# A row norm moved into the experts' loop, and scatter columns spread over four stages

**Profiler page.** One profiled execution on the slowest core, in us unless ns is written; L12 is line 12 of the kernel. 1 busy time (PEld: TensorE's weight loads), 2 busy tenths in 40 slices (PEclk: granted clock), 3 DMA queues, 4 the chain that ended last, 5 costly groups with the idle time before them and its releaser, 6 DMA issues. The chain is left out here.

```text
span 6529.9 us, 97132 instructions
## 1 busy us (share of the span) xinstructions
PE 4404.4 (67%) x18795; PEld 2961.2 (45%) x18795; DVE 3644.6 (56%) x7986; ACT 2029.4 (31%) x6928; POOL 3674.9 (56%) x3568
## 2 busy tenths in 40 slices
PE   5799955888888765991556665675565556417990
PEld 2455524666655554660344444354443344315660
DVE  8799975888888864335444444323444444530005
ACT  2488842777777750220000000130000000002221
POOL 0677776777777732673777777205777776020004
PEclk8999977898899976995776667787678767658995
DMA  3000004444544464114333333203333334333113
GB/s 106 1 1 1 1 27 111 121 120 121 120 120 120 119 83 137 52 40 152 102 102 103 102 103 102 38 23 92 102 102 103 103 103 83 106 124 99 53 59 124
DMA packets 451146, 567.92 MB, mean 87 GB/s; under 512 B 199029, under 2 KB 346613, under 8 KB 450829
## 3 DMA queue, kind: packets, MB, share of 16 engines
q0 software_dynamic: 154144, 359.82, 21.6%
q1 hardware_dynamic: 245889, 155.79, 8.6%
q10 hardware_dynamic: 51052, 51.61, 2.3%
HBM read 474.21 MB, written 99.17 MB: 88 GB/s over the span
## 5 line engine op out<-in xcount | busy, mean ns | idle before, releaser
L933 POOL DMA_INDIRECT conv_sent<-t_x,conv_few x1664 | 1624.8, 976 | 656.5 <-issue 465.4
L1690 PE MATMUL conv_sum<-conv_sent,conv_oh 128*128 128x256 f32 x3328 | 1261.8, 545 | 1033.5 <-DMA conv_sent<-t_x,conv_few 682.7
L1690 PEld LDWEIGHTS conv_sum<-conv_sent,conv_oh 128*128 128x128 f32 x3328 | 863.7, 272 | 1431.1 <-DVE acc_conv L1709 972.8
L1709 DVE TENSOR_TENSOR acc_conv<-acc_conv,conv_sum 128x256 f32 x1664 | 701.2, 421 | 1188.8 <-PE conv_sum L1690 823.8
L1021 POOL DMA_INDIRECT attend_rows<-t_h,attend_few x880 | 923.8, 1050 | 343.8 <-issue 268.7
L1121 ACT ACTIVATE attend_wr<-attend_rows,attend_wr 128x64 f32<-128x64 f32 x3520 | 863.3, 333 | 3.6
L947 ACT COPY conv_few<-idx_d 128x4 int32 (+1 forms) x416 | 80.5, 193 | 2079.0 <-DMA conv_sent<-t_x,conv_few 2079.0
L293 POOL DMA_INDIRECT slots_dst<-sort_few x481 | 599.5, 1246 | 164.8 <-issue 135.3
L1081 PE MATMUL attend_ps_sum<-attend_wr,attend_oh 128*128 128x260 f32 x1760 | 555.1, 446 | 103.2 <-DVE acc_heads L1227 103.1
L654 PE MATMUL sort_acc<-sort_masks,sort_l 128*128 128x440 f16 x3128 | 614.1, 348 | 5.2
L1152 DVE TENSOR_REDUCE attend_pmax<-attend_ps_max 128x4 f32<-128x1024 f32 x440 | 536.7, 1220 | 5.8 <-PE attend_ps_max L1058 3.6
(11 more groups left out here) (480 smaller groups left out, 6205.5 us busy)
## 6 DMA issues: line engine op xcount, KB each, us to landing
attend_line<-locals SPq DMA_DIRECT2D x110, 256.0 KB, 3.5
conv_sent<-t_x,conv_few POOLq DMA_INDIRECT x1664, 2.8
experts_w<-in_L_ffn_w_dram SPq DMA_DIRECT2D x16, 1024.0 KB, 10.1
attend_rows<-t_h,attend_few POOLq DMA_INDIRECT x880
slots_in<-zeros SPq DMA_DIRECT2D x1, 8192.0 KB
experts_x<-slots_in SPq DMA_DIRECT2D x8, 1024.0 KB, 6.0
slots_dst<-sort_few POOLq DMA_INDIRECT x481
slots_out<-experts_y POOLq DMA_DIRECT2D x8, 896.0 KB, 10.5
```

The costliest lines, as they stand in the source:

```text
L933: pool.indirect_dma_start(out=ring[:, QUAD * h + k, :], out_offset=None, in_=table[:, :], in_offset=bass.IndirectOffsetOnAxis(ap=few[:, h, ...
L1690: pe.matmul(ps_sum[:, QUAD * (k % 2) + m, 0:D], oh[:, QUAD * k + m, :], sent[:, QUAD * k + m, :], start=True, stop=True).then_inc(scattere ...
L1709: dve.tensor_tensor(here, here, ps_sum[:, QUAD * (k % 2) + m, 0:D], ALU.add).then_inc(added, 1)
```

**Old kernel.**

| what | us |
|---|---|
| median of the runs | 6514.9 |
| the profiled execution | 6531.5 |
| its span | 6529.9 |
| VectorE / GpSimd busy in it | 3644.6 / 3674.9 |
| last scatter column of the sort starts | 964.4 |
| last VectorE operation of the sort ends | 931.6 |
| first operation of the heads | 974.5 |
| two roots of the heads one after the other | 1066.72, 1080.41 |
| first operation of the stage behind attention | 2430.6 |
| its last two roots | 2509.30, 2522.55 |
| its last operation (column sums) | 2533.6 |
| first evacuation of the experts' group 0 / 1 / 2 | 2603.2 / 2656.1 / 2709.1 |
| last VectorE operation of the experts ends | 2958.5 |
| first / last VectorE operation of the preparation | 2963.0 / 3056.6 |
| first VectorE operation of the convolution | 3062.9 |

**Computes.**

```python
def _layernorm(x, eps=1e-05):
    m = jnp.mean(x, axis=-1, keepdims=True); v = jnp.var(x, axis=-1, keepdims=True)
    return (x - m) / jnp.sqrt(v + eps)

edge_index = jnp.stack([src, dst])
x = x + gat(_layernorm(x), edge_index, W, a_l, a_r)          # attention over the edges, 4 heads of 64
x = x + experts0(_layernorm(x), Wr, br, W1, b1, W2, b2, gamma, beta)   # 2 of 8 experts, chosen once
x = x + gcn(_layernorm(x), edge_index, W1, g1, b1, W2, g2, b2)         # two graph convolutions
x = x + experts1(_layernorm(x), ...)                         # 1 of 8 experts for each row

# experts0, for its one batch: the two chosen experts, their outputs weighted, then
out = layer_norm(out + x) * gamma + beta
# in gcn, for both convolutions:
dis = where(deg > 0, deg ** -0.5, 0); norm = dis[row] * dis[col]
h = segment_sum((x @ W.T)[row] * norm[:, None], col)
```

**Change tried.** The preparation stage is gone. Its row norm, the product with `dis` and the copy stand in the experts' loop on VectorE, on the rows still in SBUF; their stores go over the sync queue, and the read-back of the scattered table and its unpacking stand in the last group. `beta` is added to the residual ahead of the evacuations in place of behind the norm. The columns are now 476 in the sort (34 batches of 14, before 37 of 13), 49 in the heads (7 for each group, before 9), 49 in the stage behind attention (7 for each group, new) and 208 in the experts (16 batches of 13, before 14 of 17). The stage behind attention is unrolled; VectorE takes the next group's division and residual between the statistics and the rescaling of a group, and `x1` and `xn` have three buffers. In the heads the loads of the first two groups start without a wait, and the stores go from the scalar to the sync queue. The row norm is split into `statistics` and `rescale`.

```diff
-BATCH = 17
-LATER = 2 * GROUPS
+BATCH = 13
+LATER = 2 * GROUPS + 2
 BOTH = (TILES + 1) // 2
 MIDDLE = 14
 LOW_BITS, ONE, SECOND = 11, 4, 4096
-MIDST = 9
-EACH = 13
-FIRST = (EC - LATER * BATCH - MIDST * GROUPS) // EACH
-assert FIRST * EACH + MIDST * GROUPS + LATER * BATCH == EC
+MIDST, LASTS = 7, 7
+EACH = 14
+FIRST = (EC - LATER * BATCH - (MIDST + LASTS) * GROUPS) // EACH
+assert FIRST * EACH + (MIDST + LASTS) * GROUPS + LATER * BATCH == EC
...
+def rescale(dve, sem, rooted, g, x, out, mean, rstd, done):
+
+
     dve.wait_ge(rooted, g + 1)
     for k in range(UNROLL):
         last = dve.tensor_scalar(out[:, k, :], x[:, k, :], mean[:, k:k + 1], rstd[:, k:k + 1], ALU.subtract,
                                  ALU.mult)
-    step(last)
-    assert n[0] == LN_STEPS
+    last.then_inc(sem, 1)
+    dve.wait_ge(sem, done + LN_STEPS)
+
+
+def normalise(dve, sem, rooted, g, x, out, st, mean, rstd, var, done=0):
+
+
+    statistics(dve, sem, x, st, mean, var, done)
+    rescale(dve, sem, rooted, g, x, out, mean, rstd, done)
...
+            for g in range(2):
+                sp.dma_start(x[:, g, :, :], rows(c.x0, g, D)).then_inc(xin[g], 16)
+            for g in range(GROUPS):
+                s = g % 2
+                if g + 2 < GROUPS:
+                    sp.wait_ge(normed, g + 1)
+                    sp.dma_start(x[:, s, :, :], rows(c.x0, g + 2, D)).then_inc(xin[s], 16)
+                sp.wait_ge(pieced, g + 1)
+                sp.dma_start(rows(c.t_h, g, TW), ht[:, s, :, :]).then_inc(stored[s], 16)
...
+                root(pool, c, lnstep, rooted, passed, g, ln[2], ln[3])
+                pool.wait_ge(sent[s], 16 * LASTS * j)
+                pool.tensor_copy(few[:, s, :, :].rearrange("p b w -> p w b"),
+                                 c.trio[:, :, bass.ds(FIRST * EACH + GROUPS * MIDST + g * LASTS, LASTS)]).then_inc(copied, 1)
+                pool.wait_ge(copied, g + 1)
+                pool.sem_inc(passed, 1)
+                for n in range(LASTS):
+                    pool.indirect_dma_start(out=c.slots_dst[:, :], in_=few[:, s, n, 1:3], in_offset=None,
+                                            out_offset=bass.IndirectOffsetOnAxis(ap=few[:, s, n, 0:1], axis=0)
+                                            ).then_inc(sent[s], 16)
+            groups(pool, body)
...
+            combine_rows(0)
+            statistics(dve, lnstep, x1[:, 0], ln[0], ln[1], ln[3], 0)
+            for g in range(GROUPS):
+                q = g % 3
+                if g + 1 < GROUPS:
+                    combine_rows(g + 1)
+                if g >= 3:
+                    dve.wait_ge(used, g - 2)
+                rescale(dve, lnstep, rooted, g, x1[:, q], xn[:, q], ln[1], ln[2], g * LN_STEPS)
                 dve.sem_inc(normed, 1)
-            groups(dve, body)
+                if g + 1 < GROUPS:
+                    statistics(dve, lnstep, x1[:, (g + 1) % 3], ln[0], ln[1], ln[3], (g + 1) * LN_STEPS)
...
+                sp.wait_ge(normed2, g + 1)
+                sp.dma_start(rows(c.t_x, g, D), xs[:, :, :]).then_inc(stored2, 16)
+                sp.dma_start(rows(c.xn2, g, D), xn2[:, :, :]).then_inc(stored2, 16)
...
+            sp.wait_ge(all_sent, 1)
+            sp.dma_start(back[:, :, :], c.slots_dst[0:P * TD, :].rearrange("(p t) w -> p t w", p=P)).then_inc(returned, 16)
...
+            for k in range(2):
+                scatter(k, k, k + 1)
+            pool.wait_ge(step2, 1)
+            pool.tensor_tensor(c.dis[:, :], c.deg[:, :], c.neghalf[:, 0:1].broadcast_to([P, TILES]), ALU.pow).then_inc(powd, 1)
+
+            for g in range(GROUPS):
                 for k in range(2):
+                    pool.wait_ge(sent[k], (g + 1) * (16 * BATCH))
+                    scatter(k, 2 * g + 2 + k, 2 * g + 3 + k)
+                if g == GROUPS - 1:
+                    for k in range(2):
+                        pool.wait_ge(sent[k], (GROUPS + 1) * (16 * BATCH))
+                    pool.sem_inc(all_sent, 1)
                 root(pool, c, lnstep, rooted, passed, g, ln[2], ln[3])
+                root(pool, c, lnstep2, rooted2, passed, g, ln2[2], ln2[3])
...
+            def unpack():
+                dve.wait_ge(returned, 16)
+                dve.tensor_scalar(c.idx_d[:, 0:TD], back[:, :, 0], -1.0, float(ZROW), ALU.mult, ALU.add).then_inc(unpacked, 1)
+                dve.tensor_scalar(c.loc_d[:, :], back[:, :, 1], -1.0, None, ALU.add).then_inc(unpacked, 1)
+                dve.tensor_scalar(c.idx_d[:, TD:TD + RING], back[:, 0:RING, 0], 0.0, None, ALU.mult).then_inc(unpacked, 1)
+
             def body(g, s, j):
                 dve.wait_ge(xin[s], 32 * j + 32)
                 at = base + g * (UNROLL + 4)
+                dve.tensor_tensor(xr[:, s], xr[:, s], wide(bet), ALU.add).then_inc(step, 1)
+                dve.wait_ge(step, at + 1)
                 for k in range(UNROLL):
                     dve.wait_ge(mixed, g * UNROLL + k + 2)
                     dve.tensor_tensor(y[:, k, :], psy[:, (s + k) % 2, 0:D], xn[:, s, k, :], ALU.add).then_inc(step, 1)
-                    dve.wait_ge(step, at + k + 1)
+                    dve.wait_ge(step, at + k + 2)
                     dve.sem_inc(emptied, 1)
                 dve.tensor_tensor(y[:, :, :], y[:, :, :], bias, ALU.add).then_inc(step, 1)
-                dve.wait_ge(step, at + UNROLL + 1)
+                dve.wait_ge(step, at + UNROLL + 2)
+                statistics(dve, lnstep, y, ln[0], ln[1], ln[3], g * LN_STEPS)
+                if isinstance(g, int) and g == GROUPS - 1:
+                    unpack()
                 dve.wait_ge(stored[s], 16 * j + 16)
-                normalise(dve, lnstep, rooted, g, y, yo[:, s], *ln, done=g * LN_STEPS)
+                rescale(dve, lnstep, rooted, g, y, yo[:, s], ln[1], ln[2], g * LN_STEPS)
                 dve.tensor_tensor(yo[:, s], yo[:, s], wide(gam), ALU.mult).then_inc(step, 1)
-                dve.wait_ge(step, at + UNROLL + 2)
-                dve.tensor_tensor(yo[:, s], yo[:, s], wide(bet), ALU.add).then_inc(step, 1)
                 dve.wait_ge(step, at + UNROLL + 3)
                 dve.tensor_tensor(yo[:, s], yo[:, s], xr[:, s], ALU.add).then_inc(step, 1)
                 dve.wait_ge(step, at + UNROLL + 4)
                 dve.sem_inc(out, 1)
...
+                statistics(dve, lnstep2, yo[:, s], ln2[0], ln2[1], ln2[3], g * LN_STEPS)
+                dve.wait_ge(stored2, 32 * g + 32)
+                rescale(dve, lnstep2, rooted2, g, yo[:, s], xn2, ln2[1], ln2[2], g * LN_STEPS)
                 dis = c.dis[:, bass.ds(g * UNROLL, UNROLL)].unsqueeze(2).broadcast_to([P, UNROLL, D])
-                dve.tensor_tensor(xs[:, s], xn[:, s], dis, ALU.mult).then_inc(step, 1)
-                dve.wait_ge(step, 2 * g + 4)
+                dve.tensor_tensor(xs[:, :, :], xn2[:, :, :], dis, ALU.mult).then_inc(step2, 1)
+                dve.wait_ge(step2, 2 * g + 3)
+                dve.sem_inc(normed2, 1)
                 dve.sem_inc(passed, 1)
                 dve.tensor_copy(c.acc[:, bass.ds(g * (UNROLL * D), UNROLL * D)],
-                                xs[:, s].rearrange("p k d -> p (k d)")).then_inc(step, 1)
-                dve.wait_ge(step, 2 * g + 5)
-                dve.sem_inc(normed, 1)
+                                xs[:, :, :].rearrange("p k d -> p (k d)")).then_inc(step2, 1)
+                dve.wait_ge(step2, 2 * g + 4)
...
```

More of the change, by code:

```diff
@@ L670, in _, with statistics @@
             last.then_inc(turned, 1)
-def normalise(dve, sem, rooted, g, x, out, st, mean, rstd, var, done=0):
-    tmp = var
+def statistics(dve, sem, x, st, mean, tmp, done):
     n = [0]
@@ L695, in normalise @@
     step(dve.tensor_scalar(tmp[:, :], tmp[:, :], 1.0 / D, EPS, ALU.mult, ALU.add))
+    assert n[0] == LN_STEPS - 1
+def rescale(dve, sem, rooted, g, x, out, mean, rstd, done):
     dve.wait_ge(rooted, g + 1)
@@ L792, in _ @@
                 sp.dma_start(al[:, j, :], a.rearrange("a h d -> a (h d)").broadcast_to([P, D])).then_inc(wloaded, 16)
[L794 to L797, removed]
+            for g in range(2):
[7 more added lines that the diff above has]
+                sp.dma_start(rows(c.t_h, g, TW), ht[:, s, :, :]).then_inc(stored[s], 16)
+            sp.wait_ge(stored[0], 16 * 5)
+            sp.wait_ge(stored[1], 16 * 4)
         @block.gpsimd
@@ L823, in step @@
                 dve.wait_ge(lnstep, n[0])
-            dve.sem_inc(normed, 2)
             attention_tables(dve, c, wide, col, whole, five, tabled)
@@ L890, in body @@
                         nc.scalar.copy(c.hl[:, bass.ds(t * HEADS, HEADS)], psh[:, q, D + 4:D + 8]).then_inc(evac, 1)
-                act.wait_ge(pieced, g + 1)
-                act.dma_start(rows(c.t_h, g, TW), ht[:, s, :, :]).then_inc(stored[s], 16)
             groups(act, body)
-            act.wait_ge(stored[0], 16 * 5)
-            act.wait_ge(stored[1], 16 * 4)
         @block.tensor
@@ L903, in body @@
             def body(g, s, j):
-                pe.wait_ge(normed, g + 3)
+                pe.wait_ge(normed, g + 1)
```

(137 more changed lines are left out.)

**After the run.** Change in run time: -1.6%.

The kernel after the change takes 6408.9 us (median of four runs, 6407.6 to 6413.6) against 6515.6 us before (6514.9 to 6519.6): a ratio of 0.9836, 95% interval 0.9819 to 0.9853, or 106.7 us less. The profiled executions are both somewhat longer than the medians, 6413.6 and 6531.5 us, so the traces differ by 118.0 us, not by 106.7.

The account below looks back on a forecast made before the run. Stages run one after the other, so gains add; TensorE paces the experts, GpSimd the heads and the sort's end. 6514.9 - 80 (norm) - 9 (sort) - 13 (heads) - 2 (stage behind attention) = 6411 us, between 6390 and 6438.

Parts of the forecast that it names:

- The norm: Experts and preparation: row norm's added work, about 12 us a group, fits VectorE's 15.2 us idle, giving about 80 us.
- the way to the other side: Experts: GpSimd, with 26 columns and two roots, sets over 67 us a group, giving about 6530 us; slower 0.02.
- The sort: Sort, ending on GpSimd: five columns and three batch copies fewer give about 9 us.
- The heads: Heads, paced by GpSimd: two columns fewer shorten six periods by 2.5 us, less what TensorE and ScalarE hold back: 13 us.
- The stage behind attention: Interleaving hides the 1.8 us root wait, seven columns bring GpSimd to 12 to 13 us a group: about 2 us gained.
- The four together: Norm, sort, heads and stage behind attention: 80, 9, 13 and 2 us off 6514.9, giving 6411 us.

**Why the prediction was right, and where a step of it missed.**

The kernel was forecast at 6411 us (6390 to 6438) and took 6408.9. The mechanism that carries most of the gain was forecast rightly; that the sum came within 3 us is in part luck, as its terms missed in both directions. The main cause is that the convolution's row norm runs in idle time of the experts' loop: from the choice of experts to the convolution the trace shows 445.1 us for 527.3, 82.2 less. This holds only together with the relief of GpSimd. With the norm moved alone, the columns left as they were, the kernel took 6506.1 us beside 6532.6 before, 26.5 us less; with the columns spread alone, 6511.5 us, 21.1 less. The two together gave 106.7 us, 59 more than the sum of the parts. Point by point:

- *The norm was forecast to give 80 us, since TensorE sets the experts' group and VectorE's 12 us more fit in its 15.2 us of idle time.* 82.2 us, and the group stayed at 52.9 us. The forecast put the convolution some 24 us behind the experts' old end; it is 22 (2950.6, plus the 30.1 us by which the choice starts earlier, less 2958.5). But the argument named the wrong margin. VectorE still waits 3.4 us in a group; GpSimd, which has to make two roots in a fixed order among the columns, has 0.98 us left. With 34 columns in place of 26 its group took 62.3 us, VectorE waited 15.9 us for a root, and 55.8 of the 82.2 us were lost again. That GpSimd would fit was in the forecast only as the way to the other side, with a group of over 67 us; it was not shown from rows that it would not come to that. The time given for that way, about 6530 us, is wrong by its own terms too: 6411 us and 7 times 15 are 6516.
- *The sort was forecast to give 9 us.* It gave 6.0. The term was mis-sized: five columns and three copies fewer moved the last column by only 3.2 us, 1.2 of them because the first one started sooner. The rows of the columns sum to 591.1 us for 599.5, but the gaps ahead of them grew to 140.5 us from 135.3 (five of 1.3 to 1.5 us, where most are 0.3), and the copies took 14.2 us for 10.5. The heads came another 2.8 us sooner behind the last column. That part goes with the batches and is no scatter: from the last column's end to the heads it is 9.2 us in both traces with 37 batches of 13 columns, 6.3 to 6.4 in the three with 34 of 14, and 8.0 with 35 of 15. Its cause was not found.
- *The heads were forecast to give 13 us, with something held back by TensorE and ScalarE.* They gave 15.6: GpSimd alone set the period, 11.15 us for 13.69, and nothing was held back, though the forecast counted 12 us a group for those two engines.
- *The stage behind attention was forecast to give 2 us.* This step missed: it got 2.6 us longer (107.5 for 104.9). The pace was as forecast, 13.0 us a group in the range of 12 to 13, for 13.4 before, and gave 2.5 us. What was priced too low is the end: behind the last root lie seven columns and their landing, and the next stage started 6.85 us after the column sums in place of 1.81. With the stage's columns taken out and put into the sort, the stage took 94.3 us, its period was 11.4 us, and the next one started after 1.83 us. The profile's row of such a column ends well ahead of what it waits for: the last one ends at 2498.5 us, the next stage starts at 2505.5. The Trainium skill says in Perfetto Trace Analysis, under "DMA Instruction — SWDGE (GPSIMD)", that the profiled end of a DMA issued by GpSimd is the writing of its last descriptor, not the movement of the data. The trace agrees as far as it goes, with 7.0 us between the two here: a column of the sort lands 2.1 us after its issue, and the step to the next stage takes 1.8 us where no columns are on their way. What fills the rest is not shown.
- *The four together were forecast to give 104 us.* They gave 101.2 in the traces, the misses of 3 and 4.6 us being made up in part by 2.6 and 2.2. The times differ by 106.7. The 5.5 us between can't be given to any part of the change: the stages that were not changed scatter by more, as over six traces attention took 1316 to 1331 us and all behind the convolution's start 3459 to 3473.

What stays open: the cause of the 2.8 us at the sort's end and of the longer gaps in its columns, and what fills the 7.0 us between the last column behind attention and the next stage.

**What to carry to other kernels.**

Before work is moved into the idle time of a loop, look at every engine that the moved work calls on, the one with the small operations too: a root of 1.5 us on an engine that works through a list in order costs whatever stands ahead of it in that list. Idle time on the busiest engine of the moved work is not the margin; the margin is the smallest slack over a whole period (here 0.98 us on GpSimd, where VectorE had 15.2 idle before the change). And work put in as filler behind the last dependent step of a stage is not free: its end, landing included, is the end of the stage (here 5.0 us later).

**What the runs showed of the hardware.**

A column, which GpSimd issues in 0.96 us, takes 1.62 to 2.64 us in the stage behind attention and the experts, after the change, when it starts 0.2 to 1.3 us into a VectorE operation of 2.03 us on two operands in SBUF. Each of these rows ends 0.8 to 1.0 us behind that operation, or 0.1 us behind the copy that follows it. Timeline of GpSimd after, and of VectorE at the same time:

```profile
2617.73 0.96 POOL L1530 DMA_INDIRECT slots_dst<-experts_few  x1 [0.30 <-issue]
2618.99 2.55 POOL L1530 DMA_INDIRECT slots_dst<-experts_few  x1 [0.30 <-issue]
2621.85 2.47 POOL L1530 DMA_INDIRECT slots_dst<-experts_few  x1 [0.30 <-issue]
2624.62 0.96 POOL L1530 DMA_INDIRECT slots_dst<-experts_few  x1 [0.30 <-issue]
```

```profile
2615.44 2.39 DVE L703 TENSOR_SCALAR experts_xn<-experts_yo,experts_mean,experts_rstd 128x256 f32<-128x256 f32 x7 [1.77 <-POOL experts_rstd L723]
2617.96 2.03 DVE L1661 TENSOR_TENSOR experts_xs<-experts_xn,dis 128x1792 f32<-128x1792 f32 x1
2620.33 1.09 DVE L1665 COPY acc_conv<-experts_xs 128x1792 f32 x1 [0.34 <-DVE experts_xs L1661]
2621.46 2.03 DVE L1637 TENSOR_TENSOR experts_xr<-experts_xr,experts_bet 128x1792 f32<-128x1792 f32 x1
```

The column that starts beside the product ends 0.1 us behind the copy, and the one that starts beside the sum 0.8 us behind the sum. The column at 2617.7 started 0.2 us ahead of the product and keeps its 0.96 us, though it lies beside it for 0.7 us; the one behind the sum keeps them too. The root in the stage behind attention shows the same: 2.60 us at 2475.0, under a sum that ran until 2476.2, and 1.52 us where none ran.

```profile
2474.15 2.02 DVE L1314 TENSOR_TENSOR close_x<-acc_heads,close_x 128x1792 f32<-128x1792 f32 x1
```

The Trainium skill says in SBUF — State Buffer, under "Who interferes with whom", that an operation of VectorE with both inputs in SBUF contends with a GpSimd instruction that reads SBUF, and that the order of issue decides which of the two blocks. The trace agrees with that: the root, which started 0.8 us behind the sum, ends 1.4 us behind the sum's end, and the column that started ahead of the product was not slowed.

In the experts' group that holds these columns such delays add 3.8 us to the 26 columns (1.6, 1.5 and 0.7), more than the 0.98 us that GpSimd had left.
